# Swin block pair and non-local block on eight cores: class and maximum products of the exponent scores in row tiles, the bias product last

### What is the reference?

```python
# x: (32, 32, 32, 32); layer norm over the channels, then two blocks with shift 0 and 4, windows of
# 8x8 tokens, 8 heads of 4 channels, then a non-local block (softmax over 1024 tokens).
h = layernorm(x, n1g, n1b)                       # shift 4: h is rolled by (-4, -4)
q, k, v = (h_windows @ qw + qb)                  # q is scaled by HD ** -0.5
attn = jnp.einsum('bhnd,bhmd->bhnm', q, k)
attn = attn + bias[None]                         # relative position bias, 64 x 64 for each head
if mask is not None:                             # second block only: -100 between image regions
    attn = attn + mask                           # that meet in a window at the border
attn = jax.nn.softmax(attn, axis=-1)
o = jnp.einsum('bhnm,bhmd->bhnd', attn, v)
x = shortcut + (o @ pw + pb)
x = x + gelu(layernorm(x) @ f1w + f1b) @ f2w + f2b
...
```

### What does the change do?

In `exp_scores` the class products come directly behind the query-key products, one for each image in a tile of 32 rows, image `i` in rows `32 i` to `32 i + 31`; the constants `cls` and `off` hold their eight rows once in each such tile. Then TensorE waits for `mxx`, and the four maximum products follow, each over the 64 rows in which its `ind` has ones: images 0 and 2 in rows 0 to 63, images 1 and 3 in rows 64 to 127. The four bias products, over 128 rows as before, come last, and each of them finishes its bank and signals it. Before, the wait for `mxx` stood behind the first bias product (and the first class product), and each bank was finished before the next was begun. The layer norm steps that two units carry inside (`within(1)`) stand behind the second bias product instead of the second maximum product.

```diff
@@ shape_constants
-    for w in range(2):
-        for c in range(4):
-            r = 4 * w + c
-            cls[r, w] = kind_of == c
-            right, below = (kind_of % 2 != c % 2), (kind_of // 2 != c // 2)
-            for t, differ in enumerate(((right & False, right)[w], below, (below, right | below)[w])):
-                off[r, t] = np.where(differ, f(-100), f(0))
+    for i in range(IMGS):
+        for w in range(2):
+            for c in range(4):
+                r = C * i + 4 * w + c
+                cls[r, w] = kind_of == c
+                right, below = (kind_of % 2 != c % 2), (kind_of // 2 != c // 2)
+                for t, differ in enumerate(((right & False, right)[w], below, (below, right | below)[w])):
+                    off[r, t] = np.where(differ, f(-100), f(0))
@@ exp_scores
+                if (kind := masked_kind(u)) is not None:
+                    for i in range(IMGS):
+                        r = slice(C * i, C * i + C)
+                        nc.tensor.matmul(ps[:, EXP_BANKS[i], :], cls[r],
+                                         off[r, kind].unsqueeze(1).broadcast_to([C, NH, WTOK]), start=False, stop=False)
                 within(0)
-                kind = masked_kind(u)
+                pe.wait_ge(a_mxx, u + 1)
+                for i in range(IMGS):
+                    r = slice(64 * (i % 2), 64 * (i % 2) + 64)
+                    nc.tensor.matmul(ps[:, EXP_BANKS[i], :], ind[r, i], mxx[r, b].rearrange("p h n -> p (h n)"),
+                                     start=False, stop=False)
                 for i in range(IMGS):
                     o = ps[:, EXP_BANKS[i], :]
-                    nc.tensor.matmul(o, keyhot[:], bst[:, blk], start=False, stop=False)
-                    if kind is not None:
-                        nc.tensor.matmul(o, cls[:], off[:, kind].unsqueeze(1).broadcast_to([P, NH, WTOK]),
-                                         start=False, stop=False)
-                    if i == 0:
-                        pe.wait_ge(a_mxx, u + 1)
-                    nc.tensor.matmul(o, ind[:, i], mxx[:, b].rearrange("p h n -> p (h n)"),
-                                     start=False, stop=True).then_inc(a_s, 1)
+                    nc.tensor.matmul(o, keyhot[:], bst[:, blk], start=False, stop=True).then_inc(a_s, 1)
                     if i == 1:
                         within(1)
```

### What does the profiler show before the change?

How to read it: one execution, slowest core, us unless ns; L and a number is a source line. 1 busy time by engine, 2 the same in 40 slices (tenths; PEclk the granted TensorE clock), 3 DMA queues, 4 the chain that set the end, 5 groups by cost and what they waited for, 6 DMA issues and landing times.

```text
span 264.3 us, 8315 instructions; the slowest of 8 cores (259.1 to 264.3 us)
## 1 busy us (share of the span) xinstructions
PE 230.6 (87%) x3320; PEld 140.8 (53%) x3320; DVE 159.7 (60%) x317; ACT 174.8 (66%) x420; POOL 103.4 (39%) x141
## 2 busy tenths in 40 slices
PE   2978998999989876989999998986689999999881
PEld 1455565666645453456677655643277465655330
DVE  2137698877645348365767773424399878787312
ACT  1464677788778759646878776854323787777870
POOL 4323476766466151519888854210000001111120
PEclk9999999999999979979999999997599999999999
DMA  6428000000005100000003300001145500101001
GB/s 147 144 73 206 20 5 2 4 2 0 4 2 137 26 2 2 0 2 1 4 2 82 82 5 2 2 2 48 36 108 127 135 10 16 26 15 23 18 10 22
DMA packets 7622, 10.30 MB, mean 39 GB/s; under 512 B 1920, under 2 KB 4128, under 8 KB 7584
## 3 DMA queue, kind: packets, MB, share of 16 engines
q1 hardware_dynamic: 7136, 8.98, 14.2%
q10 hardware_dynamic: 448, 0.79, 1.0%
HBM read 2.80 MB, written 0.52 MB: 13 GB/s over the span
## 4 chain that ended last, share of the span: by engine, by line
PE 73%; DVE 11%; ACT 4%; issue 4%; DMA 3%; POOL 2%; SPq 1%; POOLq 0%; DVEq 0%; ACTq 0%
PE ps L1191 13%; PE ps L592 6%; PE ps L586 6%; PE ps L1245 6%; PE ps L576 6%; PE ps L612 5%; PE ps L598 5%; DVE mneg L863 3%; PE ps L618 3%; PE ps L460 2%; PE ps L628 2%; PE ps L550 2%; PE ps L594 2%; DMA cst<-shape_constants 2%; PE ps L381 2%
## 5 line engine op out<-in xcount | busy, mean ns | idle before, releaser
L950 POOL TENSOR_TENSOR kbx<-k,cst 64x1024 fp32r<-64x1024 f32 x30 | 57.1, 1904 | 38.4 <-ACT k L731 28.0
L863 DVE TENSOR_REDUCE mneg<-ps 128x8 f32<-128x512 f32 x64 | 42.5, 688 | 22.0 <-PE ps L576 21.2
L1297 DVE TENSOR_REDUCE m<-ps 128x1 f32<-128x512 f32 x64 | 39.9, 676 | 12.8 <-PE ps L1191 12.6
L1191 PE MATMUL ps<-rop,lop 127*128 127x512 f32 (+1 forms) x128 | 41.3, 437 | 3.8 <-DMA rop<-lo 2.2
L745 ACT ACTIVATE ex<-ps 128x512 f32<-128x512 f32 x64 | 34.6, 601 | 9.3 <-PE ps L598 8.0
L1372 ACT ACTIVATE ex<-ps 128x512 f32<-128x512 f32 x64 | 34.7, 604 | 5.6 <-PE ps L1191 5.5
L1386 POOL TENSOR_TENSOR tmp<-nd,rcp 128x128 f32<-128x128 f32 x7 | 3.2, 460 | 75.1 <-DVE rcp L1313 75.1
L1191 PEld LDWEIGHTS ps<-rop,lop 127*128 127x128 f32 (+1 forms) x128 | 22.3, 193 | 17.3 <-issue 5.7
L576 PE MATMUL ps<-kbx,qm 128*128 128x512 f32 x64 | 26.3, 458 | 5.4 <-DVE mneg L863 4.1
L592 PE MATMUL ps<-bst,keyhot 128*128 128x512 f32 x64 | 27.3, 427 | 0.0
L598 PE MATMUL ps<-mxx,ind 128*128 128x512 f32 x64 | 25.2, 393 | 0.0
(11 more groups left out here) (133 smaller groups left out, 354.9 us busy)
## 6 DMA issues: line engine op xcount, KB each, us to landing
kbx<-byr SPq DMA_DIRECT2D x4, 256.0 KB, 3.6
kbx<-bmq SPq DMA_DIRECT2D x4, 256.0 KB, 4.3
kbx<-bmq SPq DMA_DIRECT2D x8, 128.0 KB, 3.3
lop<-hi SPq DMA_DIRECT2D x6, 128.0 KB, 2.3
rop<-hi SPq DMA_DIRECT2D x6, 128.0 KB, 2.4
xa<-x_dram ACTq DMA_DIRECT2D x2, 256.0 KB, 6.2
byk<-biases_dram SPq DMA_DIRECT2D x4, 128.0 KB, 6.7
xq<-xb SPq DMA_DIRECT2D x32, 16.0 KB, 1.8
```

Source lines behind the costliest of these rows:

```text
L863: nc.vector.tensor_reduce(mneg[:, b, NH * t:NH * t + NH], ps[:, 2 + at % 2, :].rearrange("p (h m) -> p h m", h=NH), AX_X, ALU.max, negate= ...
L950: nc.gpsimd.tensor_tensor(pairs(kbx, b, a)[r], k32[r, b].unsqueeze(2).broadcast_to([64, 2, NH, WTOK]), head8[r].unsqueeze(1).unsqueeze(3). ...
L1191: return nc.tensor.matmul(out, lhs[:, i, nb * P:(nb + 1) * P], rhs[:, i, h * HALF:(h + 1) * HALF], start=True, stop=True)
L1297: nc.vector.tensor_reduce(m16[:, i % 2, nb, half:half + 1], ps[:, m % 3, :], AX_X, ALU.max).then_inc(n_red, 1)
```

### How long did it take before?

| what | value |
|---|---|
| time, median of 3 runs | 264.18 us (264.0 to 264.87) |
| the profiled execution | 266.11 us, span 264.3 us on its slowest core |
| TensorE matmul busy | 230.6 us (87%) |
| ScalarE busy | 174.8 us (66%) |
| VectorE busy | 159.7 us (60%) |
| GpSimd busy | 103.4 us (39%) |
| chain that ended last | TensorE 73%, VectorE 11%, ScalarE 4%, issue 4% |
| granted TensorE clock, mean of the span | 0.965 on the slowest core, 0.935 to 0.949 on the others |

### What was predicted before the run?

TensorE was taken to bound both attention stages, ScalarE's exponentials close behind. Nine unmasked units (1.4), four masked (2.3) and two second-last (1.6), less a few tenths at block ends, made about 4.5 us faster: 259.8 us, range 256.5 to 264.0.

### Faster or slower?

The kernel now needs 1.4% less time.

The changed kernel takes 261.1 us (median of 4 runs, 260.1 to 268.5; before, 264.18 us). The ratio is 0.986, 95% interval 0.982 to 0.990; of 264.18 us that is 3.7 us less, with 2.7 to 4.7 us in the interval. The run at 268.5 us had the cores of one die at a lower clock and is not in the ratio. In the profiled executions the spans of the eight cores have a median of 262.0 us before and 257.4 us after.

A forecast was written before the change was run, and what follows sets the result against it.

The forecast's parts named there:

- three terms of the sum: Attention units' gains: nine unmasked at 0.15 us (1.4), four masked at about 0.6 (2.3), two second-last at 0.47 and 1.17 (1.6).
- fp32r row tiles run side by side: TensorE: four maximum products take the time of two (0.47 us less), twenty class products that of five (0.70 us less per unit).
- ScalarE gives most of it back in an unmasked unit: First bank ends 0.23 us later, exponentials and keys follow, the values product waits; an unmasked unit gains only about 0.15 us.
- masked units gain 0.65 us, four of them 2.3: Banks came 0.70 us apart, slower than ScalarE, and now do not: about 0.65 us a masked unit, 2.3 us for four.
- the second-last units keep nearly all: Each block's second-last unit stages no keys, so it keeps nearly all its gain: 0.47 and 1.17 us.
- the earlier wait for the maxima costs nothing: TensorE's earlier wait for the maxima is free: they are ready at 44.53 us, before the first bias product ends.

### Why was the prediction right, and where its steps missed?

**Forecast.** It was for 259.8 us, 4.4 us less; measured were 3.7 us less by the ratio (2.7 to 4.7). The direction and the main mechanism held, all three terms of the sum were too large, and a part of the agreement is luck.

**The main cause.** The row tiles took work from TensorE, which set the pace of the attention units (two windows of all four images each) before the change, until ScalarE's chain set it. That chain runs from the first finished bank over the exponentials to the keys that the next product of TensorE waits for, and the new order made it longer. In an unmasked unit TensorE's maximum and bias products fell from 1.94 to 1.70 us, but the first exponential moved from 0.82 to 1.26 us behind them, and the unit went only from 7.05 to 7.00 us. In a masked unit the products, with the class products among them, fell from 2.89 to 2.14 us and the unit from 7.99 to 7.44. Both fit the larger of two limits: 5.11 us plus TensorE's products (7.05 unmasked and 8.00 masked before the change), and 5.74 us plus the time to the first exponential (7.00 and 7.44 after it). With three quarters of one exponential of four left out, and TensorE's instructions untouched, the units of the changed kernel fell to 6.80 and 7.24 us, and those of the kernel before stayed at 7.05 and 7.99. That shows which engine sets the unit in which kernel.

**Step "fp32r row tiles run side by side": right, but mis-sized.** The forecast took four maximum products in pairs to cost two full-row steps (0.47 us saved) and four class products to cost one (0.70 us saved). They cost more: the two pairs take 0.66 us and not 0.46, and the four class tiles 0.44 us and not 0.23. The forecast had left out that each change of tile shape costs about 0.2 us. The new order has one such change more in an unmasked unit (from the pairs to the full rows) and two more in a masked one. What was saved is 0.24 us in an unmasked and 0.75 us in a masked unit, 0.24 x 11 + 0.75 x 5 = 6.4 us of TensorE's work, not 11. That the changes of shape are the reason is shown by a kernel with two more of them in each unit. It had the same products, but two maximum products, their two bias products, and then the other two of each. They took 2.08 us instead of 1.70, the unit 7.20 us, and the kernel was no faster than the one before the change (ratio 0.9995, 0.996 to 1.003). The page "TensorEngine Tiling (Array Packing)" of the Trainium skill, Key Properties, says that a change of tiling mode drains TensorE. By that rule the order with fewer changes wins, and the two kernels agree (units of 7.00 and 7.20 us).

**Step "ScalarE gives most of it back in an unmasked unit": right, but mis-sized.** It named the place, the values product that waits for the keys. The forecast had the first bank 0.23 us later and a gain of 0.15 us a unit. The first exponential came 0.44 us later (one product and one change of tile shape), and the gain was 0.05 us. The trace after shows the wait that was forecast, 0.20 us in front of the values product, absent before. With all products over the full rows again, but in the new order, the first exponential came 1.52 us behind the first product, the unit took 7.27 us, and the kernel was slower than before the change (ratio 1.011, 1.007 to 1.016): the order alone costs, and the tiles pay for it.

**Step "masked units gain 0.65 us, four of them 2.3": too high.** The four together gained 1.3 us. The one in mid-block gained 0.55 us, as the two limits say (8.00 before and 7.44 after); the first gained 0.41 us. The third-last unit of the second block gained 0.13 us: there GpSimd sets the pace after the change. The rows of that unit in the changed kernel, TensorE's and GpSimd's, show it (L631 is the projection, which waits for `ots`):

```profile
147.63 0.51 PE L592 MATMUL ps<-off,cls 32*128 32x512 f32 x4
148.07 0.73 PE L598 MATMUL ps<-mxx,ind 64*128 64x512 f32 x4
148.73 1.20 PE L602 MATMUL ps<-bst,keyhot 128*128 128x512 f32 x4
149.33 2.06 ACT L748 ACTIVATE ex<-ps 128x512 f32<-128x512 f32 x4 [1.71 <-PE ps L602]
150.49 0.43 PE L631 MATMUL ps<-ots,wp 128*32 128x64 f32 x16 [0.56 <-issue]
```

```profile
144.69 3.89 POOL L953 TENSOR_TENSOR kbx<-k,cst 64x1024 fp32r<-64x1024 f32 x2 [0.70 <-ACT k L734]
148.63 0.95 POOL L1530 MEMSET lop<- 32x1024 f32 x1
149.66 0.72 POOL L962 TENSOR_TENSOR ots<-nd,rden 128x256 f32<-128x256 f32 x1
```

The class products take 0.44 us, the maximum products 0.66. TensorE is then through with its bias products and stands idle for 0.56 us; `ots` is ready at 150.38, behind the key spread (L953) and a memset that GpSimd does in order. The key spread waits for the keys, so ScalarE's later chain delays it too. With the class products in row tiles but each bank finished as before the change, the spread began 2.23 us ahead of the unit's query-key products and not 1.90 us (one core of each), and this unit took 7.80 us instead of 8.13. The last masked unit gained 0.2 us (5.65 to 5.46 from its query-key products to its sums, median of the cores).

**Step "the second-last units keep nearly all": right for the first, too high for the second.** They gained 0.42 us of 0.47 forecast, and 0.76 us of 1.17. The second is the size of the tiles again, 0.75 us saved in a masked unit.

**Step "the earlier wait for the maxima costs nothing": right.** In an unmasked unit of the changed kernel they are ready 0.51 us before the first maximum product starts (50.66 and 51.17 us), and among TensorE's waits over both attention stages (slowest core) there is none in front of a maximum product.

**The sum.** With these sizes the units give 0.38 + 0.10 in the unmasked ones (1 to 5, 10 and 12), 0.42 + 0.76 in the second-last, 0.29 in units 8 and 9 together (unit 8, unmasked, lost 0.13), 0.55 in unit 11, 0.13 in unit 13, and 0.2 in the last: 2.8 us, at the lower end of what was measured (units 0 and 7, whose times spread over the cores, are left out). The forecast's three terms make 1.4 + 2.3 + 1.6 = 5.3 us; it took 0.8 us from them, called a few tenths, for the ends of the blocks. Against them stand 0.35 us for the unmasked units, 1.3 for the masked and 1.2 for the second-last. So the forecast came out near the measured 3.7 us with terms that were too large, and by a deduction that it did not work out; that is luck. The difference between 2.8 and 3.7 us is within the interval of the measurement. Something else may have helped, the clock: in the profiled execution before the change five of eight cores had a granted clock of 0.86 (a mix of 1.2 and 2.4 GHz) between 112 and 124 us, and those took 19.5 us for units 8 and 9 instead of 18.0; after it, one core had such a dip (0.72, and 20.1 us). The slowest core, which sets the time, was among them in both. The same stretch of core 0, before and after (columns: stretch, length, busy us of each engine, granted clock, DMA share, GB/s):

```profile
112.00:124.00 12.00, 10.62 (x111) 6.82 (x110) 6.31 (x11) 7.10 (x20) 5.53 (x7) 0.86 0.01 1
```

```profile
112.00:124.00 12.00, 10.11 (x178) 6.53 (x178) 8.48 (x14) 8.19 (x27) 6.74 (x10) 1.00 0.01 2
```

Whether the change has a part in this is open. In single executions of the other kernels no core showed the dip in that stretch (only the class products in row tiles, or only the maximum products), four of eight did (banks finished two by two), or five (new order over the full rows). With the shortened exponential it was three of eight in the changed kernel and none in the kernel before, so the kernel before runs without the dip too. Open in the same way are 0.27 us of unit 7 and what lies between the blocks, and 0.7 us behind the sums of the last unit. There the clock differed as well: from 170 to 200 us the granted clock was 0.83 on six cores and 0.94 on two before the change, and 0.89 on all eight after it.

### What carries over to other kernels?

Before you count the products that a pipeline engine saves, write down the second limit: which wait ends next if this engine is faster, and by how much is it short now (here TensorE's limit of 7.05 us less ScalarE's of 5.74 + 0.82 = 6.56 us, 0.49 us, and the change itself made ScalarE's longer by 0.44 us). Products that finish several banks should be ordered for the first finished bank as well as for their sum. Row tiles pay when products of one tile shape stand together; each change of shape costs about as much as one full-row step (0.2 against 0.23 us).

### What did the runs show of the hardware?

- fp32r products in row tiles run side by side like the fp32 ones: four of 32 rows, 497 ns each, together 0.44 us; two of 64 rows together 0.42 us when the pair stands alone, and two pairs 0.66 us, so the second adds 0.24 us.
- A change of tile shape costs TensorE about 0.2 us: two changes more in a unit took 0.38 us. About half of it stands behind the change, where the first step takes 0.34 us and the next 0.23, and half ahead of it, where the last step takes 0.32 us. The page "TensorE: Matmul & The Clock Gate" of the Trainium skill, Measured speedup vs the span model, gives 3.07 times for four row tiles of 32 rows. Here four class tiles, with the changes of shape on both sides of them, take 0.44 us in place of four steps of 0.23, 2.1 times.
- The unmasked unit periods agree within 0.03 us over eight cores, while the spans of the eight cores in one execution of the kernel before lay between 259.1 and 264.3 us; small changes were told apart by the period.
